# The refining steps of the inverse norms on GpSimd, and bias products and first projections under other work

### What does this kernel compute?

```
x = x + mlstm_cross_attention(layernorm(x), ctx, ctx)        # 4 heads of 32
x = x + stack(layernorm(x))                                  # the 6 layers below
for i in range(6):
    # attention: 16 heads of 64, a band of 32 tokens
    q, k, v = split(shift_tokens(x) @ Wqkv[i])               # 128 -> 3 x 1024
    q = q / max(norm(q), 1e-12) * q_scale ; k likewise       # norm over the 64 of a head
    q, k = rotary(q, k)
    x = x + softmax(8 * q k^T + mask) v @ Wo[i]
    # feed-forward
    h = layernorm(shift_tokens(x)) * g + b
    a, gate = split(h @ W1[i] + b1)                          # 128 -> 2 x 341
    x = x + a * gelu(gate) @ W2[i] + b2
```

### What was edited?

The guard and the guess stay on VectorE, which also makes `sss`, a scaled copy of the sums. The other refining steps become ten `tensor_tensor` operations on GpSimd, each of 128 x 64, each behind a wait for the one before. In the step they stand ahead of the first scaling. The 72 bias products are split over three places of the first stage, their result goes to a corner of the bank S1; four projections of step 0 with their squares, sums, rotations and additions go ahead of the last transposes of the first stage; the closing transposes and adds for units 0 to 6 go into the last three steps. Warm-up products around these places are removed, and some loads are reordered.

```diff
-NEWTON = 9
+NEWTON = 10
...
+            def refine(p):
+                if not live(p):
+                    return
+                y, b, c = nwt[:, 0, :], nwt[:, 1, :], nwt[:, 2, :]
+                const = lambda i: cst[:, i:i + 1].broadcast_to([128, 64])
+                pool.wait_ge(guessed, 2 * p + 2)
+                for k in range(NEWTON):
+                    since(pool, newton, NEWTON * p + k)
+                    if k in (0, 6):
+                        op = gps.tensor_tensor(b, y, y, ALU.mult)
+                    elif k in (1, 7):
+                        op = gps.tensor_tensor(c, b, ss[:] if k == 1 else sss[:], ALU.mult)
+                    elif k == 2:
+                        op = gps.tensor_tensor(b, c, const(3), ALU.add)
+                    elif k == 3:
+                        op = gps.tensor_tensor(b, b, c, ALU.mult)
+                    elif k == 4:
+                        op = gps.tensor_tensor(b, b, const(4), ALU.add)
+                    elif k == 5:
+                        op = gps.tensor_tensor(y, b, y, ALU.mult)
+                    elif k == 8:
+                        op = gps.tensor_tensor(c, c, const(5), ALU.add)
+                    else:
+                        op = gps.tensor_tensor(rinv[:], c, y, ALU.mult)
+                    op.then_inc(newton, 1)
...
                 rotary_sum(k - 2, 1, 2)
                 split_lo_at(q, 2, L, 2)
+                refine(k - 2)
                 scale_qk(k - 2, 0, 0)
...
             def newton_ops(p):
-                if live(p):
-                    for k in range(NEWTON):
-                        norm_op(p, k)
+                if not live(p):
+                    return
+                dve.wait_ge(ss_red, 8 * p + 8)
+                ts(ss[:], ss[:], 1e-24, None, ALU.max).then_inc(guarded, 1)
+                dve.wait_ge(guarded, p + 1)
+                ts(nwt[:, 0, :].bitcast(I32), ss[:].bitcast(I32), -0.5, MAGIC, ALU.mult, ALU.add).then_inc(guessed, 1)
+                ts(sss[:], ss[:], -0.5 * 0.375 ** 3, None, ALU.mult).then_inc(guessed, 1)
...
+            bias_products(0, 2)
             pe.wait_ge(gates_kept, 2 * UNITS)
-            warm(4)
             pe.wait_ge(scan_step, 4)
...
+            bias_products(2, 3)
             pe.wait_ge(scan_step, 7)
-            warm(4)
             weight_rows(0)
...
+            pe.wait_ge(g_exp, UNITS)
+            pe.wait_ge(x1_kept, UNITS - 3)
+            pe.wait_ge(h_normed, UNITS - 1)
+            pe.wait_ge(h_squared, UNITS - 1)
+            for u in range(2):
+                project(0, 0, u, True, 0, hoisted=True)
             x1_transposes(UNITS - 2)
-            pe.wait_ge(x1_kept, UNITS - 1)
-            warm(12)
+            for u in range(2, 4):
+                project(0, 0, u, True, 0, hoisted=True)
+            bias_products(3, DEPTH)
             x1_transposes(UNITS - 1)
-            pe.wait_ge(tabs_ready, 1)
-            pe.wait_ge(x1_kept, UNITS)
...
                 project(k, 0, 1, opening(q, 0), L, [(ot_evac, k - 2, 2 * k - 2), (rope_done, k - 1, 8 * k - 2)])
-                bias_products_at(q, L, [(rope_done, k - 1, 8 * k)])
                 transposes(k - 1, 0, 0, [(rope_done, k - 1, 8 * k)])
...
+            def end_units(first, end):
+                pe.wait_ge(ot_evac, 2 * PAIRS)
+                pe.wait_ge(pt_evac, 2 * PAIRS)
+                for u in range(first, end):
+                    pe.wait_ge(ffn_done, PAIRS - NQUAD + 2 * u + 2)
+                    since(pe, end_add, u - 1)
+                    for j in range(4):
+                        o = u * 512 + j * 128
+                        last = nc.tensor.transpose(END[u % 2][:, j * 128:(j + 1) * 128], xT[:, o:o + 128], ident[:])
+                    last.then_inc(end_mm, 1)
```

More of the change, by code:

```diff
@@ L91, in transformer_program @@
         WOB, CEB, DNB = O1, T0, P[2]
+        LAST_MIX, LAST_X1 = (S0, S1), P[2]
+        END = (O0, S0)
+        ENDING = {1: (0, 3), 2: (3, 6), 3: (6, 7)}
         QKV = [P[0], P[1]]
@@ L105, in transformer_program @@
         twin = sb("twin", [128, 128], BF16)
-        cst = sb("cst", [128, 4])
+        cst = sb("cst", [128, 8])
         rot_base = sb("rot_base", [128, 4 * DH])
@@ L134, in transformer_program @@
         ss = sb("ss", [128, 64])
+        sss = sb("sss", [128, 64])
         nwt = sb("nwt", [128, 3, 64])
@@ L171, in transformer_program @@
         cT = [early_c[u // 4][:, (u % 4) * 512:(u % 4) * 512 + 512] for u in range(UNITS)]
+        mixed_in = [OT] * (UNITS - 1) + [LAST_MIX]
+        x1_bank = [TP[0]] * 5 + [LAST_X1] * 3
+        shift_sums = SC[1][:, 448:448 + 6 * DEPTH]
         xlT = [xT[:, u * 512:(u + 1) * 512] for u in range(UNITS)]
@@ L219, in transformer_program @@
             sem, ("fsq_done", "fln_done", "frs_done", "gelu_done", "whi_done"))
+        guarded, guessed = sem("guarded"), sem("guessed")
         ss_red, newton, rope_done, s_max, s_sub, e_sum, e_inv = map(
@@ L271, in live, with ahead @@
             return not isinstance(p, int) or 0 <= p < PAIRS
+        def ahead(p, a=0, u=0):
+            return isinstance(p, int) and p == 0 and a == 0 and u < 4
         def since(eng, signal, count):
@@ L313, in _ @@
             sp.dma_start(causal[:], causal_c).then_inc(ld_small, 16)
-            sp.dma_start(w_raw[:], wqkv[0]).then_inc(ld_wqkv, 16)
+            sp.dma_start(vecs_all[:], vec).then_inc(ld_vec, 16)
+            sp.dma_start(w1_raw[:], w1[0]).then_inc(ld_w1, 16)
+            for layer in range(1, DEPTH):
+                sp.dma_start(w1_all[layer], w1[layer]).then_inc(ld_bias, 16)
             sp.dma_start(rot_base[:], rot_c).then_inc(ld_tab, 16)
@@ L321, in _ @@
                 sp.dma_start(scales[:, :, 2 * k + 1, 32:64], rep[:, :, 0:32]).then_inc(ld_tab, 16)
[L322 to L325, removed]
+            sp.dma_start(w_raw[:], wqkv[0]).then_inc(ld_wqkv, 16)
             sp.dma_start(wo_s[:], wo[0]).then_inc(ld_wo, 16)
@@ L357, in _ @@
             gps.memset(cst[:, 2:3], NORM32 * 1e-6).then_inc(const_made, 1)
+            gps.memset(cst[:, 3:4], -10.0 / 3.0).then_inc(const_made, 1)
+            gps.memset(cst[:, 4:5], 5.0).then_inc(const_made, 1)
+            gps.memset(cst[:, 5:6], 1.5 * 0.375).then_inc(const_made, 1)
             gps.memset(vst[:, :, XD], 1.0).then_inc(const_made, 1)
@@ L410, in split_lo, with stationary_lo @@
                 gps.tensor_tensor(w_lo[:, sl], w_raw[:, sl], w_hi[:, sl].bitcast(F32), ALU.subtract).then_inc(wlo_done, 1)
-            def stationary_lo(p, a, j):
-                if not live(p):
+            def stationary_lo(p, a, j, hoisted=False):
+                if not live(p) or (ahead(p) and not hoisted):
                     return
@@ L425, in stationary_lo, with rotary_sum @@
                 pool.wait_ge(xs_ready, n + 1)
-            def rotary_sum(p, a, u):
-                if not live(p):
+            def rotary_sum(p, a, u, hoisted=False):
+                if not live(p) or (ahead(p, a, u) and not hoisted):
                     return
@@ L500, in _ @@
                     split_lo(0, i)
+                if i in (6, 7):
+                    stationary_lo(0, i - 6, 0, hoisted=True)
+                if i == UNITS:
+                    rotary_sum(0, 0, 0, hoisted=True)
+            for u in range(1, 4):
+                rotary_sum(0, 0, u, hoisted=True)
             for q in range(3):
@@ L562, in gate_transposes, with bias_products @@
                 last.then_inc(gates_back, 1)
[L564 to L568, removed]
+            def bias_products(first, end):
                 pe.wait_ge(ld_w1, 16)
@@ L571, in bias_products_at @@
                 pe.wait_ge(ld_vec, 16)
-                for layer in range(DEPTH):
+                for layer in range(first, end):
                     shift = vecs_all[:, layer * NVEC + 1:layer * NVEC + 2]
@@ L576, in bias_products_at @@
                             o, j = part * FF + c * 128, 6 * layer + 3 * part + c
-                            last = mm(TURN[0][0][0:FCH[c], j:j + 1], w1_all[layer][:, o:o + FCH[c]], shift, start=True, stop=True)
-                last.then_inc(bias_mm, 1)
-                pe.wait_ge(vec_ready, 1)
+                            last = mm(shift_sums[0:FCH[c], j:j + 1], w1_all[layer][:, o:o + FCH[c]], shift, start=True, stop=True)
+                if end == DEPTH:
+                    last.then_inc(bias_mm, 1)
             def weight_rows(u):
@@ L628, in mixed_values @@
                 pe.wait_ge(weighted, u + 1)
-                since(pe, h_normed, u)
-                since(pe, h_squared, u)
+                if u < UNITS - 1:
+                    since(pe, h_normed, u)
+                    since(pe, h_squared, u)
                 for c in range(16):
@@ L633, in mixed_values, with project @@
                         o = (c % 8) * 33
-                        last = mm(OT[c // 8][HALVES[b], o:o + 33], gexp[u % 3][HALVES[b], c * 64:(c + 1) * 64],
```

(138 more changed lines are left out.)

### What does the profiler show before the change?

One profiled execution on the slowest core, in us unless ns is written; L12 is line 12 of the kernel. 1 busy time (PEld: TensorE's weight loads), 2 busy tenths in 40 slices (PEclk: granted clock), 3 DMA queues, 4 the chain that ended last, 5 costly groups with the idle time before them and its releaser, 6 DMA issues.

```text
span 2923.9 us, 107356 instructions
## 1 busy us (share of the span) xinstructions
PE 2822.6 (97%) x38755; PEld 2289.1 (78%) x38755; DVE 2682.8 (92%) x4723; ACT 2308.3 (79%) x4230; POOL 2362.8 (81%) x2207
## 2 busy tenths in 40 slices
PE   7789999999999999999999999999999999999998
PEld 3567888878888878888878888878888877888886
DVE  5569999999999999999999999999999999999995
ACT  3447888888888888888878888888888887888885
POOL 2568888888888888888888888888888888888883
PEclk9779999999999999999999999999999999999999
DMA  4000000000000001000000000000000000000001
GB/s 134 24 1 2 1 0 0 0 14 26 1 0 0 0 2 38 2 0 0 0 2 14 26 0 0 0 1 14 26 0 0 0 0 15 5 1 0 0 0 30
DMA packets 22939, 27.89 MB, mean 10 GB/s; under 512 B 6465, under 2 KB 19777, under 8 KB 21953
## 3 DMA queue, kind: packets, MB, share of 16 engines
q1 hardware_dynamic: 22720, 24.99, 2.7%
HBM read 22.89 MB, written 2.10 MB: 9 GB/s over the span
## 4 chain that ended last, share of the span: by engine, by line
PE 89%; DVE 4%; issue 3%; ACT 2%; POOL 1%; DVEq 0%; ACTq 0%; POOLq 0%
PE o L779 11%; PE s L735 7%; PE o L766 7%; PE o L718 6%; PE s L748 6%; PE p L718 6%; PE p L808 5%; PE p L706 5%; PE p L707 4%; PE p L708 4%; PE p L821 4%; PE s L808 3%; PE t L706 2%; PE o L706 2%; PE o L707 2%
## 5 line engine op out<-in xcount | busy, mean ns | idle before, releaser
L434 POOL TENSOR_TENSOR arena<-arena 128x512 f32<-128x512 f32 x768 | 974.6, 1286 | 52.1 <-POOL xs_lo L423 44.3
L443 POOL TENSOR_TENSOR arena<-arena,rinv 128x512 f32<-128x512 f32 x768 | 778.4, 1045 | 185.2 <-DVE rinv L1474 185.2
L1435 DVE TENSOR_REDUCE ss<-sq 128x8 f32<-128x512 f32 x768 | 498.5, 669 | 1.8 <-ACT sq L1055 1.6
L452 POOL TENSOR_TENSOR es<-es,sinv 128x1024 f32<-128x1024 f32 x192 | 365.5, 1904 | 128.0 <-DVE sinv L1515 127.2
L1083 ACT ACTIVATE es<-es 128x1024 f32<-128x1024 f32 x192 | 203.8, 1061 | 252.6 <-DVE es L1498 247.4
L779 PE MATMUL o<-oT,wo_s 128*128 128x256 f32 x1536 | 358.0, 386 | 0.0
L779 PEld LDWEIGHTS o<-oT,wo_s 128*128 128x128 f32 x1536 | 284.7, 190 | 41.5
L706 PE MATMUL p<-w_hi,xs_hi 128*128 128x512 f32 x576 | 289.0, 502 | 5.8 <-DVE arena L1448 4.3
L1489 DVE TENSOR_REDUCE smax<-s 128x16 f32<-128x1024 f32 x192 | 229.4, 1195 | 49.9 <-PE s L735 49.7
L1092 ACT COPY pT<-s 128x1024 f32<-128x1024 f32 x192 | 194.8, 1015 | 72.8 <-PE s L748 70.5
L718 PEld LDWEIGHTS p<-ident,arena 128*128 128x128 f32 x1536 | 192.2, 142 | 59.0 <-POOL arena L443 4.2
(11 more groups left out here) (226 smaller groups left out, 7271.4 us busy)
## 6 DMA issues: line engine op xcount, KB each, us to landing
w_raw<-in_wqkv SPq DMA_DIRECT2D x6, 1536.0 KB, 7.0
wo_s<-in_wo SPq DMA_DIRECT2D x6, 512.0 KB, 3.6
out_x<-xtok SPq DMA_DIRECT2D x8, 256.0 KB, 3.0
w_raw<-in_w SPq DMA_DIRECT2D x6, 341.0 KB, 3.8
xtok<-in_x SPq DMA_DIRECT2D x3, 512.0 KB, 7.1
arena<-in_ctx SPq DMA_DIRECT2D x3, 512.0 KB, 7.3
w_s<-in_w SPq DMA_DIRECT2D x6, 192.0 KB, 3.5
oT<-in_w SPq DMA_DIRECT2D x3, 341.0 KB, 6.8
```

The source lines that it names most:

```text
L434: gps.tensor_tensor(ad[:, c, :], cr[:, c, :], ur[:, c, :], ALU.add).then_inc(add_done, 1)
L443: gps.tensor_tensor(g3(ad[:, c, :], DH), g3(ad[:, c, :], DH), bc(rinv[:, 8 * c:8 * c + 8], DH), ALU.mult).then_inc(rv_done, 1)
L452: gps.tensor_tensor(g3(es[:, a, :], S), g3(es[:, a, :], S), bc(sinv[:, a, :], S), ALU.mult).then_inc(pn_ready, 1)
L1435: v.tensor_reduce(ss[:, 8 * c:8 * c + 8], g3(sq[:, u, :], DH), AX_X, ALU.add).then_inc(ss_red, 1)
```

### How long did it take before?

| what | before |
|---|---|
| median of 3 runs | 2926.07 us (2922.95 to 2927.67) |
| the profiled execution's own time | 2925.66 us |
| its span | 2923.9 us, granted clock 0.984 |
| busy share of the span | PE 97%, DVE 92%, POOL 81%, ACT 79% |
| shares of the chain that ended last | PE 89%, DVE 4%, issue 3%, ACT 2%, POOL 1% |
| first projection of step 0 starts / end of its inverse norms | 141.4 us / 163.9 us |
| last feed-forward residual ends / last of the eight closing adds ends | 2913.3 us / 2919.8 us |

### What happened to the run time?

Slower: a run takes 5.0% more time than it did.

The changed kernel takes 3073.82 us (median of 4 runs, 3061.93 to 3074.86) against 2926.83 us before: a ratio of 1.050, 95% interval 1.047 to 1.052. The profiled execution has a span of 3073.1 us at a granted clock of 0.983, 149.2 us more than before.

A forecast was written before the change was run, and what follows sets the result against it. TensorE was taken to bound the steady step, busy 27.75 of 28.02 us. 2926 us plus 200 for late transposes minus 30 of one-time gains made 3096; predicted 3095 us, range 2970 to 3190.

The forecast's parts named there:

- That relief for VectorE buys nothing in itself: Steady step: VectorE has 1.2 us to spare and TensorE bounds, so taking work off VectorE gains nothing by itself.
- That the chain would make the first transposes late: Steady step: transposes of scaled q and k start about 2.2 us late, nearly all of it recurring in each step.
- The time of one GpSimd operation: Refining chain on GpSimd: 0.28 us for 128x64 plus 0.19 us waiting, 0.47 us apiece, 4.7 us for ten.
- The start of the chain: Refining on GpSimd: starts near 765.3 us, once the guess and scaled sums are there, and ends near 770.0.
- The counter-case: GpSimd operations follow closely, VectorE guesses earlier, chain fits the slack: 2896 us; faster by over 0.2% given 0.16.
- The one-time gain: Start and end: bias products 13.9 us, warm-up products 4.8, hoisted projections and closing adds 11; together about 30 us saved.
- The sum: Whole kernel: 2926 us before, plus 200 us for the steps, minus 30 us of one-time gains, 3096 us.
- the step term: Steady steps: 2.1 us lost in each of about 95 steps, 200 us in all.

### Why the kernel became slower, and where the forecast was off

The main cause is the length of the chain of dependent operations on GpSimd. In each of the 96 steps TensorE transposes q and k only once they are scaled by the inverse norms. On VectorE seven operations stood between the guess and the first scaling, and the stretch took 2.00 us; on GpSimd ten stand there, and it takes 4.23 us. Half a microsecond of the difference was slack, and the remaining 1.7 us lengthened the step, as TensorE was busy for 27.75 of its 28.02 us and could not make up for the wait. The steady step grew from 27.98 to 29.69 us. With only the refining put back on VectorE the kernel took 2912.4 us instead of 3073.8; with six operations on GpSimd instead of ten (the second refining round left out) it took 2922.2 us.

Point by point:

- **That relief for VectorE buys nothing in itself** held. Its busy share fell from 92% to 83%, and the time rose; with the refining back on VectorE the share was 92% again, and the time was the lowest of all, 2912.4 us.
- **That the chain would make the first transposes late, in every step, and TensorE would hand this on undiminished** held. In a steady step of the changed kernel TensorE's weight load waits 1.86 us for the first scaling; in the whole execution the transposes waited 95 times, 144.8 us in all, and before 4 times, 1.7 us in all.
- **The time of one GpSimd operation was mis-sized.** It was put at 0.47 us (0.28 busy, 0.19 of waiting for its forerunner, the gap between the two halves of the remainder). Measured is 0.385 us from start to start: 0.29 to 0.32 us busy and only about 0.08 us until the next. The chain takes 3.8 us and not 4.7. The Trainium skill, GPSIMD Engine Reference, section 3.1, gives about 2.6 cycles per element for a `tensor_tensor` addition of two inputs on GpSimd; at its 1.2 GHz that is an estimate of 2.17 ns per element. The trace agrees for the part that grows with the size: a 128 x 512 takes 1.29 us and a 128 x 64 with two inputs 0.32 us, which is 2.17 ns for each of the 448 elements by which they differ.
- **The start of the chain was put too early.** The forecast let the first GpSimd operation start as soon as the guess ended. Measured, the scaled sums and a semaphore took another 0.27 us, and 0.17 us passed between the last refining operation and the first scaling. So the stretch from guess to scaling was put at 4.7 us and is 4.23: the two errors have opposite signs, and the second hid a part of the first. Together they made 2.1 us per step of what is 1.74, and 200 us of what is 165.
- **The counter-case**, that operations on GpSimd follow each other as closely as on VectorE and that the relieved VectorE guesses earlier, failed on both counts. They follow every 0.385 us and not every 0.26, and the guess took 1.32 us beside GpSimd's addition, as before. With that addition moved away the guess took 0.20 us. The Trainium skill, SBUF — State Buffer, section "Who interferes with whom", says that of a VectorE instruction in a two-port mode, which a `tensor_scalar` can enter, and a GpSimd instruction, the one that comes first holds the shared ports for its whole length and the other waits. The two traces agree: the guess began 0.02 us behind the addition and ended 0.05 us after it.
- **The one-time gain was mis-sized.** It was put at 30 us and is 16.2: 15.2 at the start and 1.0 at the end. All 13.9 us of the bias products were taken as gone, but the 36 of the last three layers still take 6.63 us on the chain. At the end, the last add now follows the last residual after 1.6 us instead of 6.5, but the closing transposes and adds for the other units stand among TensorE's last steps, and the last residual comes 22.5 us after the last out product instead of 17.3. The refining on GpSimd also costs in the first steps: without it the start is 20.5 us shorter instead of 15.2. What each of the moved parts brings by itself was not tried.
- **The sum**, 3096 us, was 22 us too high, as the step term was over by 35 us and the one-time gain by 14. That the sum came nearer than its largest term is in part luck: too large a gain hid a part of too large a loss.

The rival, that GpSimd has too much work rather than a too long chain, explains little of it. Eight added operations of the same size that stood in GpSimd's waits, with the refining on VectorE, cost 28 us; ten in the chain cost about 160. At least a part of the 28 us came through the chain too, as VectorE's refining operations took 0.36 us instead of 0.22 beside the added ones. But order counts beyond the first scaling: with one addition moved behind six scalings the first transposes waited 0.73 us instead of 1.86, and the kernel still took 3059.6 us, since the projection of the second half then waited for another result of GpSimd later in the same step, the rounding remainder of its input.

### What carries over to other kernels?

That an engine has 4.5 us of idle time in a step of 28 us does not mean that it can take over a chain: read what its results are awaited by, and how much slack lies between the two, before its busy share. A chain of small dependent operations should be priced by the distance from start to start on the engine that gets it, and every operation beyond the slack is paid in each step. When one wait is shortened, look for the next operand that the same in-order engine delivers; here it lay 0.4 us behind.

### What did the runs show of the hardware?

- A `tensor_tensor` of 128 x 64 on GpSimd is busy for 0.32 us with two different full inputs and for 0.29 us where one is a constant that is broadcast or both are the same tile; in a chain through semaphores they follow each other every 0.385 us. On VectorE such a chain has 0.23 us busy and 0.26 us from start to start.
- VectorE's integer guess on 128 x 64 takes 0.20 us while GpSimd is idle and 1.32 us when a GpSimd addition of 128 x 512 (1.29 us) begins just ahead of it.
- VectorE's refining operations on 128 x 64 take 0.22 to 0.23 us while GpSimd is idle; most of them take 0.36 us beside GpSimd operations of the same size.
- In the kernel with the refining back on VectorE, the gap ahead of the first projection of a step was longer than in the kernel before, whose steps have the same operations, and 0.13 us of the step's 0.19 us lie there. What causes it was not tried.
